# Mixed attention in smaller tiles of the array: the two mixing products and the order of the values' product

### What is the reference?

```python
scores = einsum('bhid,bhjd->bhij', q, k) / sqrt(D)
kerple = -p * log1p(a * dist)                          # per head
combined = concatenate([attn_t, kerple_t], axis=-1)    # (b, i, j, 32): scores and kerple of all heads
hdn = gelu(combined @ w1 + b1)                         # 32 -> 32
refined = hdn @ w2 + b2                                # 32 -> 16
scores = where(causal, scores + kerple + refined, -inf)
weights = softmax(scores)
out = einsum('bhij,bhjd->bhid', weights, v)
y = out.reshape(b, L, H * D) @ w_o
```

### What does the change do?

The first mixing product takes for each half only the 64 rows whose weights are not zero. The second takes four tiles of 64 rows by 32 columns, without the zero blocks. The values' product walks through the key blocks outside and alternates between two heads inside.

```diff
                         for half in range(2):
-                            ins = mm(PS[:, 2 + 2 * (n % 2) + half, 0:width(ib, g)], W["e_mix_scores"][:, P * half:P * (half + 1)],
-                                     mixed(ib, g, 0, width(ib, g)), start=True, stop=True)
+                            four = slice(64 * half, 64 * half + 64)
+                            ins = mm(PS[:, 2 + 2 * (n % 2) + half, 0:width(ib, g)],
+                                     W["e_mix_scores"][four, P * half:P * (half + 1)],
+                                     mixed(ib, g, 0, width(ib, g))[four, :], start=True, stop=True)
                         ins.then_inc(e_m1, 1)
...
-                        for half in range(2):
-                            at = 64 * half
-                            ins = mm(PS[at:at + 64, 6 + n % 2, 0:width(ib, g)],
-                                     W["e_mix_back"][:, P * half + at:P * half + at + 64],
-                                     e_hidden[:, n % 2, half, 0:width(ib, g)], start=True, stop=True)
+                        for two in range(2):
+                            own = slice(64 * two, 64 * two + 64)
+                            for half in range(2):
+                                at = 64 * half + 32 * two
+                                ins = mm(PS[at:at + 32, 6 + n % 2, 0:width(ib, g)],
+                                         W["e_mix_back"][own, P * half + at:P * half + at + 32],
+                                         e_hidden[own, n % 2, half, 0:width(ib, g)], start=True, stop=True)
                         ins.then_inc(e_m2, 1)
...
                     for c in range(8):
-                        for a in range(2):
-                            o = PS[64 * a:64 * a + E_HD, 4 + c // 4, P * (c % 4):P * (c % 4 + 1)]
-                            for jb in range(ib + 1):
+                        for jb in range(ib + 1):
+                            for a in range(2):
+                                o = PS[64 * a:64 * a + E_HD, 4 + c // 4, P * (c % 4):P * (c % 4 + 1)]
                                 ins = mm(o, V[:, jb, 2 * c + a, :], probs_T(ib)[:, jb, :, 2 * c + a], start=jb == 0, stop=jb == ib)
```

### What does the profiler show before the change?

One profiled execution on the slowest core, in us unless ns is written; L12 is line 12 of the kernel. 1 busy time (PEld: TensorE's weight loads), 2 busy tenths in 40 slices (PEclk: granted clock), 3 DMA queues, 4 the chain that ended last, 5 costly groups with the idle time before them and its releaser, 6 DMA issues.

```text
span 5114.0 us, 56000 instructions
## 1 busy us (share of the span) xinstructions
PE 3947.9 (77%) x19664; PEld 2230.5 (44%) x19664; DVE 2357.7 (46%) x6344; ACT 1703.0 (33%) x3857; POOL 979.2 (19%) x1385
## 2 busy tenths in 40 slices
PE   4688867788677886778866888678886788867888
PEld 2435444354443544435444354443443444434444
DVE  3463534635346443454434544346444454444543
ACT  1224412244122441224412344123441235313253
POOL 1031210311103111032110321104211041110411
PEclk8777977789778897788967889678896788967888
DMA  2101200011000210002100011000110001110011
GB/s 89 14 0 33 39 26 14 0 38 33 26 14 1 41 31 26 14 1 40 30 26 14 3 38 31 26 14 6 36 32 27 10 6 36 32 30 7 6 36 32
DMA packets 94033, 121.90 MB, mean 24 GB/s; under 512 B 22049, under 2 KB 86561, under 8 KB 92322
## 3 DMA queue, kind: packets, MB, share of 16 engines
q1 hardware_dynamic: 89890, 112.72, 10.2%
q0 software_dynamic: 3840, 5.27, 0.6%
HBM read 31.57 MB, written 2.10 MB: 7 GB/s over the span
## 4 chain that ended last, share of the span: by engine, by line
PE 49%; DVE 13%; issue 12%; SPq 8%; ACT 8%; DMA 6%; POOL 3%; POOLq 0%; DVEq 0%; ACTq 0%
SPq L363 7%; PE banks L1401 7%; PE banks L1417 3%; PE banks L1383 3%; PE banks L1445 3%; PE banks L1195 3%; PE banks L1362 2%; PE banks L1363 2%; DMA arena<-mixed_scores 2%; PE banks L1189 2%; DMA e_values<-arena 2%; DMA mixed_scores<-arena 2%; PE banks L1248 2%; PE banks L1236 1%; PE banks L1104 1%
## 5 line engine op out<-in xcount | busy, mean ns | idle before, releaser
L656 ACT ACTIVATE e_hidden<-e_hidden 128x448 f32<-128x448 f32 (+15 forms) x512 | 335.3, 656 | 743.2 <-DVE e_hidden L1008 742.5
L416 POOL TENSOR_TENSOR rstd<-var_plus_eps,constants 128x4 f32<-128x4 f32 x80 | 81.4, 1017 | 2102.0 <-DVE var_plus_eps L766 2102.0
L1008 DVE TENSOR_TENSOR e_hidden<-banks,e_hidden_table 128x448 f32<-128x448 f32 (+15 forms) x512 | 369.0, 721 | 179.1 <-PE banks L1401 177.3
L1401 PE MATMUL banks<-arena,weights_e 128*128 128x256 f32 (+7 forms) x1024 | 364.4, 484 | 57.7 <-DMA arena<-mixed_scores 56.4
L1417 PE MATMUL banks<-e_hidden,weights_e 128*64 128x32 f32 (+15 forms) x2048 | 368.7, 445 | 43.2 <-ACT e_hidden L656 41.3
L486 POOL TENSOR_TENSOR arena<-arena,weights_e 128x160 f32<-128x160 f32 (+7 forms) x256 | 199.3, 778 | 852.2 <-PE banks L1401 851.6
L1401 PE MATMUL banks<-mixed_scores,weights_e 128*128 128x128 f32 (+7 forms) x1024 | 307.0, 438 | 37.4 <-DMA mixed_scores<-arena 31.8
L1104 PE MATMUL banks<-weights_a,x_normed 128*128 128x128 f32 x256 | 78.8, 459 | 286.2 <-DVE x_normed L770 286.2
L1048 DVE TENSOR_TENSOR x<-banks,x 128x128 f32<-128x128 f32 x32 | 9.3, 292 | 595.5 <-PE banks L1452 595.5
L1219 PE MATMUL banks<-e_values,mixed_scores 128*128 128x512 bf16 (+3 forms) x512 | 159.3, 330 | 159.3 <-DMA e_values<-arena 151.7
L1401 PEld LDWEIGHTS banks<-arena,weights_e 128*128 128x128 f32 x1024 | 175.2, 195 | 233.5 <-issue 147.1
(11 more groups left out here) (280 smaller groups left out, 7912.1 us busy)
## 6 DMA issues: line engine op xcount, KB each, us to landing
mixed_scores<-w_proj_dram SPq DMA_DIRECT2D x8, 2560.0 KB, 10.3
arena<-mixed_scores SPq DMA_DIRECT2D x32, 256.0 KB
arena<-mixed_scores SPq DMA_DIRECT2D x32, 240.0 KB
arena<-mixed_scores SPq DMA_DIRECT2D x32, 224.0 KB
arena<-mixed_scores SPq DMA_DIRECT2D x32, 208.0 KB
mixed_scores<-arena SPq DMA_DIRECT2D x32, 192.0 KB
mixed_scores<-arena SPq DMA_DIRECT2D x32, 176.0 KB
mixed_scores<-arena SPq DMA_DIRECT2D x80, 64.0 KB
```

Of the source, the lines that this page charges most:

```text
L656: A(hid, hid, ACT.Gelu).then_inc(e_gelu, 1)
L1008: V_.tensor_tensor(e_hidden[:, n % 2, :, 0:w], PS[:, k:k + 2, 0:w], e_hidden_table[:, :, at:at + w], ALU.add).then_inc(e_hadd, 1)
L1401: ins = mm(PS[:, 2 + 2 * (n % 2) + half, 0:width(ib, g)], W["e_mix_scores"][:, P * half:P * (half + 1)], mixed(ib, g, 0, width(ib, g)), st ...
```

### What were the times without the change?

| | |
|---|---|
| median of the timed runs | 5118.08 us |
| span of the profiled execution | 5114.0 us |
| TensorE (PE) busy | 3947.9 us, 77% |
| VectorE (DVE) busy | 2357.7 us, 46% |
| ScalarE (ACT) busy | 1703.0 us, 33% |
| first mixing product, L1401 | 364.4 + 307.0 us busy, 2048 passes |
| second mixing product, L1417 | 368.7 us busy, 2048 passes |
| values' product, L1445 | 2560 passes, 183.4 us busy for 1536 of them |
| chain of waits: TensorE / VectorE / issue / queue SP / ScalarE / DMA | 49 / 13 / 12 / 8 / 8 / 6% |
| queue SP's waits for the values' product, last sequence | 2.2 us, 2 times, longest 1.6 us |

### Did it help?

The edit saved 1.6% of the run time.

The changed kernel takes 5033.81 us (median of four runs, 5027.91 to 5055.89) against 5119.38 us for the kernel before (5112.16 to 5124.50): a ratio of 0.984, 95% interval 0.982 to 0.986. It is faster by about 86 us, less than half of the 188 us that were forecast. The spans of the two profiled executions differ by 81 us (5114.0 to 5033.0), 10 us in each sequence.

A forecast was written before the change was run, and what follows sets the result against it. TensorE sets a mixing step's pace (2.76 us), transfers next (2.57 us each). Mixing 14 us plus values' product 7.5 and 2 us make 23.5 us in each of eight sequences, 188 us: 4930 us, 8 in 10 between 4865 and 5015.

The forecast's parts named there:

- alternating between two column halves should halve: Values' product, 96 passes in 11.28 us: alternating should halve it, 7.5 us in the last block, 2 us in the blocks before.
- its two column halves already overlap: Second mixing product, 1.03 us: its column halves were said to run side by side already, so it gains nothing.
- the mixing steps: Last block's steps, 2.76 us by TensorE, would wait for transfers at 2.57 us; 3.5 us saved per block, 14 a sequence.
- the second product gains nothing: Second mixing product, 1.03 us: four quarter tiles still stream every column, with twice the passes, at little cost.
- the forecast's way to a slower kernel: Second product's small tiles run one after another: eight passes of 0.4 us, a 4.2 us step, near 5500 us; slower 0.06.
- the clock: Whole kernel: less gain comes if the clock falls as TensorE idles more; no size given.

### Why the direction was right and the size wrong

**The main cause of the measured 86 us** is the first mixing product on half the rows: 1.88 us became 1.07 us for 480 columns. The windows below open just before such a product, so that the count in brackets is that of the passes started (us; TensorE's busy time and passes; granted clock, DMA share, GB/s). In the kernel before, its four passes started one by one:

```profile
5043.43:5043.93 0.50, 0.49 (x1) 1.00 0.39 82
5043.43:5044.30 0.87, 0.86 (x2) 1.00 0.34 71
```

In the kernel after, where two passes sit on different rows, they start two at a time:

```profile
4970.24:4970.26 0.02, 0.01 (x2) 1.00 0.00 0
4970.24:4970.80 0.56, 0.55 (x4) 1.00 0.00 0
```

The mixing stages shrank by 9.6 us a sequence, 77 us in all eight. No run changed this product alone: with the second product put back the kernel still took 5045.2 us, and the values' product gave 9.5 us, so most of the gain is left to it. That the stages shrank no further is the transfers' doing: with transfers of the same size that copy each partition to itself, about 1.1 us each instead of 2.6, the changed kernel took 4784.0 us and the kernel before 5020.7 us, so the same change was then worth 237 us.

**The failed step: "alternating between two column halves should halve" the values' product.** Counted were 7.5 us for the last row block and 2 us for the others in each sequence, 76 us in all. The last block's product fell from 15.5 to 14.3 us in the mean of the eight sequences, 9.5 us in all, and the queue's wait for the product in the last sequence only from 2.2 to 1.3 us. The step took it that the two halves did not yet run side by side. They did. Windows of the kernel before, from just before the last block's first pass:

```profile
5081.93:5082.79 0.86, 0.86 (x4) 1.00 0.00 0
5081.93:5083.70 1.77, 1.77 (x12) 1.00 0.04 9
```

The first four passes start alone, about 0.22 us apart; then eight start in 0.91 us, two in about 0.23. Alternating could only fill the places where a pass ran alone, as at the start of a block, and saved about 1 us.

What sets the 0.22 us is the moving operand. It takes every sixteenth float32 of a row. With neighbouring elements and nothing else changed (so other numbers, not the right product), a pair of passes took 0.109 us at full clock and the kernel 4984.4 us. With neighbouring elements in the old order of heads the kernel took 4989.4 us: the stride costs about half of the product, the order little. The Trainium skill, page "SBUF — State Buffer", section "Door 1: The DMA port swizzle", says that reads in one 16-byte line run at full bandwidth and that each access that crosses to a new line pays; here the elements are 64 bytes apart, and the trace agrees, at twice the time. At half the clock a pair with neighbouring elements took 0.216 us and a strided one still 0.22, so there the stride cost next to nothing.

How did the forecast miss it? It read from the second mixing product, whose four passes of 480 columns took 1.03 us where four full-width ones took 1.88 us, that "its two column halves already overlap". That reading was right, as windows of the kernel before show:

```profile
5045.24:5045.26 0.02, 0.01 (x2) 1.00 0.99 205
5045.24:5045.72 0.48, 0.47 (x4) 1.00 0.08 21
```

Two passes start together and the next two 0.45 us later. The Trainium skill, page "TensorEngine Tiling (Array Packing)", section "Key Properties", says that different tiles can load weights and multiply in parallel; the trace agrees. But that product is written one half after the other, and its halves overlap all the same. So the values' product, also written one half after the other, could be expected to overlap already. A number in the rows said that something else held it back: 0.118 us a pass for 128 columns, where 1.03 us for four times 480 columns gives 0.069.

**Right in kind, too large: the mixing steps.** The forecast gave 3.5 us to each of four row blocks, 14 us a sequence, because transfers at 2.57 us would hold the steps back. In the mean of the eight sequences the blocks saved 5.5, 0.0, 1.4 and 2.7 us, 9.6 in all. A step behind the last transfer takes 2.0 to 2.2 us, forecast 2.15. The first block, with its short transfers, gained most; the second gained nothing.

**Right: the second product gains nothing.** It took 1.01 us against 1.03, and the kernel with it undone took 5045.2 us, not told apart from 5033.8. The tiles of the second product did not run one after another, the forecast's way to a slower kernel: eight passes took no longer than four.

**Named but not priced: the clock.** TensorE waited longer for transfers, and its mean granted clock over the span fell from 0.805 to 0.790. Windows of the second row block's mixing in the last sequence (us; busy time and instructions of each engine; then the granted clock), in the kernel before:

```profile
4876.40:4908.00 31.60, 27.70 (x172) 17.02 (x168) 15.48 (x54) 12.61 (x21) 9.88 (x28) 1.00 0.26 55
```

in the kernel after:

```profile
4799.40:4831.10 31.70, 26.52 (x236) 12.57 (x232) 15.51 (x54) 12.62 (x22) 9.86 (x28) 0.84 0.27 55
```

and in the changed kernel with the quick transfers:

```profile
4582.70:4608.30 25.60, 22.34 (x236) 11.43 (x232) 15.48 (x54) 12.54 (x22) 9.86 (x28) 1.00 0.21 68
```

About 10 us of this block ran at half clock in the kernel after, with steps of 1.7 to 2.0 us there and of 1.2 us right behind, and its gain was lost; with quick transfers the clock stayed at 1.00 and the block took 25.6 us. Behind the third block's steps, the chain of waits of the kernel after has, for transposes,

```profile
4908.19 1.97 PE banks L1438 x8
```

where the kernel before has

```profile
4987.12 1.25 PE banks L1433 x8
```

The windows of the kernel after show a granted clock of 0.64 there:

```profile
4905.00:4914.00 9.00, 8.12 (x30) 4.49 (x29) 3.66 (x10) 3.58 (x7) 0.00 (x0) 0.64 0.00 0
```

From the end of this block's mixing to the next block's first transfer it took 26.2 us instead of 23.8 in this sequence; over all blocks and sequences these stretches grew by 7 us. The clock was not varied by itself: the quick transfers took away most of the waits and of the low clock together, so the share of each in the 237 us is open.

The 104 us between 4930 and 5034, from all eight sequences of the two traces: 66 us from the values' product (76 counted, 9.5 found), 35 us from the mixing steps (112 counted, 77 found), 7 us from the longer stretches between the blocks. That adds up to 108; the rest of the kernel and the spread of the runs make the difference.

### What carries over to other kernels?

Before counting on tiles that overlap, look in the trace whether they do already: count the passes that start in a short window, since the order in the program does not tell. Then divide a pass's time by its columns and compare it with another pass of the same tile shape: if it is much longer, look at how its moving operand lies in memory, not at the order of the passes. When TensorE is relieved in a pipeline that transfers feed, the gain ends where the transfers' pace begins, and here the granted clock fell with the waiting. A quick way to price such a limit is to run both versions with transfers of the same size and a simpler pattern. No run here has a kernel that computes the right product with neighbouring elements; what it would cost to lay them out so is open.

### What did the runs show of the hardware?

- A float32 pass of 128 columns on 128 rows by 64 columns, a pass of the other column half beside it, took about 0.22 us with elements 64 bytes apart, at granted clocks of 0.50 and 1.00 alike. With neighbouring elements it took 0.109 us at 1.00 and 0.216 us at 0.50.
- Two column halves ran side by side though the program finishes one half first: in the kernel before, after four passes alone in 0.86 us, eight passes of the values' product started in 0.91 us.
- Gathering 8 partitions into 128 took 2.6 us a transfer in the last block (16 in 41.9 us); copying the same bytes from each partition to itself 1.08 us (16 in 17.3 us).
- Two products on halves of the rows took 1.07 us where two on all rows took 1.88 us, and a kernel that puts tiles of 64 rows by 128 columns and of 128 rows by 64 columns in turn was not measurably slower than one whose tiles all have 64 rows.
- After TensorE had stood still for 5.40 us, the next step's products took 1.86 and 1.61 us, where the same shapes took 1.02 and 0.90 us 3 to 6 us later.
